# Output projection and first dense layer multiplied into one matrix on the chip, and the first gelu jobs in halves

## The edit

The ao stage is gone. Wo and w1 are loaded in f32 (w1 to the staging tile), and their product is made in four parts of 128 x 512, two plain f32 matmuls each, after the guard matmuls of attention jobs 13, 21, 29 and 45; after job 46 the new bias is made with 16 f32 matmuls of one column. ScalarE and VectorE split each part from PSUM into w1's high and low parts. Stage h now reads the attention's output, split into aT by ScalarE and GpSimd. The loads and splits of w2 wait until the staging tile is free (its high parts at jobs 56 and 57 instead of 27 and 35); the clearing of the expert rows is issued ahead of them. Three h jobs instead of two ao and two h jobs are woven into the end of the attention. The first three gelu jobs of each chunk are issued with the first half of the contraction of all three, then the second half.

```diff
-AHEAD_AT = (1, 1, 4, 6)
+AHEAD_AT = (1, 2, 4)
+FUSED_AT = (13, 21, 29, 45, 46)
-EARLY_HI, EARLY_LO = (4, 5, 19, 27, 35), (12, 12, 21)
+EARLY_HI = (56, 57)
+HALVES_FIRST = 3
...
+                    if t - 1 in FUSED_AT:
+                        yield "fuse_hi", FUSED_AT.index(t - 1)
                     if 0 <= t < n_jobs:
                         yield "guard", t
+                    if t in FUSED_AT:
+                        yield "fuse", FUSED_AT.index(t)
+                    if t - 1 in FUSED_AT:
+                        yield "fuse_lo", FUSED_AT.index(t - 1)
...
+        def fuse_tensor(pe, i, ps):
+            if i == 0:
+                pe.wait_ge(LD["ld_wo"], 16)
+                pe.wait_ge(LD["ld_w1"], 16)
+            if i < FUSED - 1:
+                rows_, _, cols_ = fused_part(i)
+                for o in range(KD):
+                    mm = nc.tensor.matmul(ps, Wo[:, o, rows_], staged[:, o, cols_], start=(o == 0), stop=(o == KD - 1))
+            else:
+                pe.wait_ge(L["cols"], 16)
+                for k in range(KW):
+                    for o in range(KD):
+                        mm = nc.tensor.matmul(ps[:, k:k + 1], staged[:, o, k * P:k * P + P], bo[:, o:o + 1],
+                                              start=(o == 0), stop=(o == KD - 1))
+            mm.then_inc(d["fuse_full"], 1)
+
+        def fuse_act(act, i, ps):
+            if i < FUSED - 1:
+                act.wait_ge(d["fuse_full"], i + 1)
+                nc.scalar.copy(w1.hi[fused_part(i)[1]], ps).then_inc(d["fuse_hi"], 1)
+
+        def fuse_vector(dve, i, ps):
+            if i < FUSED - 1:
+                dve.wait_ge(d["fuse_hi"], i + 1)
+                w = fused_part(i)[1]
+                nc.vector.tensor_tensor(w1.lo[w], ps, w1.hi[w].bitcast(F32), ALU.subtract).then_inc(d["fuse_out"], 1)
+            else:
+                dve.wait_ge(d["fuse_full"], FUSED)
+                nc.vector.tensor_tensor(b1[:, :], ps[:, 0:KW], b1_in, ALU.add).then_inc(d["fuse_out"], 1)
...
-            yield from jobs_of("ao", 0, range(KD), "act")
...
-                    if c + 1 < CHUNKS:
-                        yield from jobs_of("ao", c + 1, range(KD), "act")
...
-                if stage == "ao":
-                    weights("Wo")
+                if stage == "h":
+                    if n == 0:
+                        pe.wait_ge(d["fuse_out"], FUSED)
                     pe.wait_ge(d["at_lo"], c + 1)
                     for k in range(KD):
-                        mm = mm3(ps, parts(Wo, ALL, k, cols_), parts(cT, ALL, k, ALL), k == 0, k == KD - 1)
-                if stage == "h":
-                    weights("w1")
-                    pe.wait_ge(d["parts"], split_no["ao", c, KD - 1])
-                    for k in range(KD):
-                        mm = mm3(ps, parts(w1, ALL, k, cols_), parts(aoT, ALL, k, ALL), k == 0, k == KD - 1)
+                        mm = mm3(ps, parts(w1, ALL, k, cols_), parts(aT, ALL, k, ALL), k == 0, k == KD - 1)
...
+                if stage == "gelu" and i < HALVES_FIRST:
+                    if i == 0:
+                        weights("fc1")
+                        for k in range(KD):
+                            pe.wait_ge(d["parts"], split_no["y", c, k])
+                            for j in range(HALVES_FIRST):
+                                mm = mm3(bank(e, n + j), parts(fc1, ALL, k, slice(j * P, j * P + P)), parts(x1, ALL, k, ALL),
+                                         k == 0, k == KD - 1)
+                                if k == KD - 1:
+                                    mm.then_inc(d["a_full"], 1)
+                    continue
...
+                    load_fused(sp)
+                    clear_rows(sp)
                     load_pieces(sp, EARLY, None)
-                    clear_rows(sp)
```

More of the change, by code:

```diff
@@ L60 @@
 NUMBER = {"_pool": len(OF_POOL), "_act": len(OF_ACT), "_dve": K_SPARSE - len(OF_POOL) - len(OF_ACT)}
-AHEAD_AT = (1, 1, 4, 6)
-EARLY_HI, EARLY_LO = (4, 5, 19, 27, 35), (12, 12, 21)
+AHEAD_AT = (1, 2, 4)
+FUSED_AT = (13, 21, 29, 45, 46)
+FUSED = len(FUSED_AT)
+EARLY_HI = (56, 57)
+HALVES_FIRST = 3
 LAG = 12
@@ L175, in bass_adaln_ffn @@
             "pv_done", "ot_out", "on_full", "recip", "on_out", "at_full", "at_out")
[L177 to L183, removed]
+        way_sems = [sem(f"way{i}") for i in range(max(len(ATTENTION_SEMS), len(FEW_SEMS)))]
         def setup_dve(dve):
@@ L234, in __init__ @@
             def __init__(self, at):
-                self.s = {k: way_sem(k) for k in FEW_SEMS}
+                self.s = dict(zip(FEW_SEMS, way_sems))
                 self.identb = sb("few_identb", [P, P], BF16, at)
@@ L356, in misc_order @@
                         order.append(("qat_out", i))
+                    if what == "fuse":
+                        order.append(("fuse_out", i))
                     if what == "norm":
@@ L406, in misc @@
                     if n >= 2:
-                        pe.wait_ge(self.s[order[n - 2][0]], order[n - 2][1] + 1)
+                        before, k = order[n - 2]
+                        pe.wait_ge((d if before == "fuse_out" else self.s)[before], k + 1)
                     return self.misc_bank(name, i)
@@ L472, in tensor @@
                     u = i // JOBS
+                    if what == "fuse":
+                        fuse_tensor(pe, i, misc("fuse_out", i))
                     if what == "ahead":
@@ L617, in act @@
                         nc.scalar.copy(qa[:, :, :, 16:32], q).then_inc(self.s["q_hi"], 1)
+                    if what == "fuse_hi":
+                        fuse_act(act, i, self.misc_bank("fuse_out", i))
                     if what == "guard":
@@ L738, in vector @@
                 for what, i in self.due():
[L739 to L742, removed]
+                    if what == "fuse_lo":
+                        fuse_vector(dve, i, self.misc_bank("fuse_out", i))
                     if what == "guard":
@@ L753, in vector @@
                                                     ALU.max, negate=True).then_inc(self.s["g_max"], 1)
-                        split_lo(nc.vector, dve, [k for k, at in enumerate(EARLY_LO) if at == i])
                     if what == "weigh":
@@ L761, in vector @@
                         if i == UNITS * JOBS - 2:
-                            split_lo(nc.vector, dve, range(3, len(early)))
+                            split_lo(nc.vector, dve, EARLY)
                     if what == "norm":
@@ L780, in __init__ @@
                 self.sh = sh
-                self.s = {k: way_sem(k) for k in ATTENTION_SEMS}
+                self.s = dict(zip(ATTENTION_SEMS, way_sems))
                 self.nd = self.np = self.na = 0
@@ L1407, in __init__ @@
                 self.lo = sb(name + "_lo", [P] + shape, F32R, at)
+        aT = Split("aT", [KD, QC])
+        V = sb("V", [P, 3, QC], F32)
         cT = Split("cT", [KD, QC])
-        aoT = Split("aoT", [KD, QC])
-        V = sb("V", [P, 3, QC], F32)
         WcB = Split("WcB", [B, KW, P])
@@ L1448, in bass_adaln_ffn @@
         with ExitStack() as first_layers:
-            Wo = Split("Wo", [KD, D], first_layers)
             w1 = Split("w1", [KD, WIDTH], first_layers)
+            Wo = sb("Wo", [P, KD, D], F32, first_layers)
+            b1 = sb("b1", [P, KW], F32, first_layers)
+            sb("spare", [P, KD * D - KW], F32, first_layers)
             w2 = Split("w2", [KW, D], first_layers)
@@ L1498, in bass_adaln_ffn @@
         early, late = [], []
[L1499 to L1502, removed]
+        for h in range(2):
+            early.append(("w2", flat(w2, h * 1024, 1024), [("w2", h * 1024, 1024)]))
         for h in range(2):
@@ L1511, in bass_adaln_ffn @@
         ready_at = {name: i + 1 for i, (name, _, _) in enumerate(pieces)}
-        LD = {k: sem(k) for k in ("ld_stage0", "ld_stage1", "w_hi", "w_lo0", "w_lo1", "ld_rw", "ld_residual")}
+        LD = {k: sem(k) for k in ("ld_wo", "ld_w1", "ld_stage0", "ld_stage1", "w_hi", "w_lo0", "w_lo1", "ld_rw", "ld_residual")}
         stage_loads = [0, 0]
@@ L1520, in load_pieces @@
             for i in which:
-                if i >= 2:
+                if i < 2:
+                    sp.wait_ge(d["fuse_full"], FUSED)
+                else:
                     sp.wait_ge(LD[f"w_lo{i % 2}"], i // 2)
@@ L1549, in bass_adaln_ffn @@
         d = {k: sem(k) for k in (
-            "a_full", "a_out", "v_full", "v_out", "parts", "at_hi", "at_lo",
+            "fuse_full", "fuse_out", "fuse_hi", "a_full", "a_out", "v_full", "v_out", "parts", "at_hi", "at_lo",
             "rt_exp", "rt_sub", "rw_ready", "self_dense", "stored0", "stored1",
@@ L1560, in bass_adaln_ffn, with load_fused, fused_part @@
         VBANK = [psO[:, 0, :], psO[:, 1, :], psM[:, 0, :], psM[:, 1, :]]
-        bo, b1, b2, f1b = cols[:, 0:2], cols[:, 2:10], cols[:, 10:12], cols[:, 12:20]
+        bo, b1_in, b2, f1b = cols[:, 0:2], cols[:, 2:10], cols[:, 10:12], cols[:, 12:20]
+        def load_fused(sp):
```

(47 more changed lines are left out.)

## The computation

```python
# attention with 16 heads of 16: sparse or dense by lam, one choice per batch element
out = out.transpose(0, 2, 1, 3).reshape(Bb, Ss, Dd)
a = out @ Wo.T + bo                       # output projection, 256 -> 256
h = relu(a @ w1 + b1)                     # 256 -> 1024
x = x + h @ w2 + b2                       # 1024 -> 256
# second block
g = gelu(x @ fc1_w.T + fc1_b)             # 256 -> 1024
c = concat(g @ fc2_w.T + fc2_b, g @ experts_w[expert of the batch element].T + bias)
x = x + mixture_of_two_of_eight_experts(c)
```

## Baseline

| | before |
|---|---|
| time, median of 3 | 529.23 us |
| the profiled execution's own time | 528.2 us |
| its span | 526.2 us |
| TensorE (PE) matmuls busy | 469.9 us (89%) |
| VectorE (DVE) busy | 388.5 us (74%) |
| ScalarE (ACT) busy | 257.5 us (49%) |
| GpSimd (POOL) busy | 93.5 us (18%) |
| mean granted TensorE clock | 0.986 |

### Its profile

How to read it: one execution, slowest core, us unless ns; L and a number is a source line. 1 busy time by engine, 2 the same in 40 slices (tenths; PEclk the granted TensorE clock), 3 DMA queues, 4 the chain that set the end, 5 groups by cost and what they waited for, 6 DMA issues and landing times.

```text
span 526.2 us, 7586 instructions
## 1 busy us (share of the span) xinstructions
PE 469.9 (89%) x2479; PEld 322.2 (61%) x2479; DVE 388.5 (74%) x763; ACT 257.5 (49%) x506; POOL 93.5 (18%) x97
## 2 busy tenths in 40 slices
PE   2997979999999999897999999999999898988881
PEld 1344544444444544445888888888888687877760
DVE  4897979979997989784975687378836783633286
ACT  2015467787777776763453545263625243533300
POOL 3011010012111113000100016002500240465600
PEclk9999999999999999999999999999999999898996
DMA  7700020599600000012141301110201015353266
GB/s 232 223 0 1 0 73 9 203 329 340 209 1 0 1 1 2 0 32 67 54 99 41 121 0 61 60 41 1 83 0 41 21 65 157 101 161 112 93 200 204
DMA packets 23823, 45.25 MB, mean 86 GB/s; under 512 B 7922, under 2 KB 17522, under 8 KB 23506
## 3 DMA queue, kind: packets, MB, share of 16 engines
q1 hardware_dynamic: 21138, 37.46, 22.9%
q0 software_dynamic: 2640, 7.24, 3.8%
HBM read 35.29 MB, written 23.00 MB: 111 GB/s over the span
## 4 chain that ended last, share of the span: by engine, by line
PE 39%; DVE 6%; another core or an unknown queue 3%; ACT 2%; issue 1%; DMA 1%; SPq 0%; ACTq 0%; DVEq 0%
PE psG L1630 5%; PE psG L1632 5%; PE psG L1631 5%; PE psS L1632 4%; PE psS L1630 4%; PE psS L1631 4%; PE psO L1630 2%; PE psO L1632 2%; PE psO L1631 2%; DVE attT L1918 1%; PE psM L1630 1%; PE psM L1632 1%; PE psM L1631 1%; DMA back<-expert_results 1%
## 5 line engine op out<-in xcount | busy, mean ns | idle before, releaser
L674 ACT ACTIVATE Pr<-psS 128x512 f32<-128x512 f32 x128 | 69.7, 600 | 39.3 <-PE psS L531 38.9
L751 DVE TENSOR_REDUCE few_Qa<-psG 128x2 fp32r<-128x512 f32 x116 | 74.5, 684 | 12.3 <-PE psG L516 12.3
L759 DVE SCALAR_TENSOR_TENSOR Pr<-Pr,few_W 128x1024 f32<-128x1024 f32 x64 | 79.1, 1242 | 2.8 <-ACT Pr L674 2.6
L514 PE MATMUL psG<-few_KG,QG 128*128 128x512 f32 x116 | 53.1, 498 | 3.3 <-DVE few_Qa L751 3.1
L531 PE MATMUL psS<-few_QAT,few_KP 128*128 128x512 f32 x128 | 48.8, 454 | 4.1 <-ACT Pr L674 2.4
L1870 DVE TENSOR_TENSOR hT_lo<-V,hT_hi 128x512 fp32r<-128x512 f32 x64 | 44.3, 693 | 2.2
L516 PE MATMUL psG<-Mneg,few_identb 128*128 128x512 bf16 x116 | 45.2, 390 | 0.0
L384 POOL TENSOR_TENSOR few_Qa<-Qn,few_Qa 128x256 fp32r<-128x256 f32 x16 | 18.4, 1153 | 139.5 <-ACT few_Qa L617 139.5
L1868 DVE CAST hT_hi<-V 128x512 fp32r<-128x512 f32 x64 | 27.2, 425 | 18.3 <-ACT V L1805 11.1
L531 PEld LDWEIGHTS psS<-few_QAT,few_KP 128*128 128x128 f32 x128 | 20.8, 189 | 29.5 <-issue 25.5
L1852 POOL DMA_INDIRECT expert_results<-block_out,block_rows x31 | 30.1, 970 | 39.2 <-ACT block_out L1786 32.6
(11 more groups left out here) (299 smaller groups left out, 1152.8 us busy)
## 6 DMA issues: line engine op xcount, KB each, us to landing
expert_rows<-blank_dram SPq DMA_DIRECT2D x8, 1548.0 KB, 23.8
block_rows<-expert_rows SPq DMA_DIRECT2D x31, 129.0 KB, 2.6
back<-expert_results SPq DMA_DIRECT2D x6, 512.0 KB, 6.5
Pr<-xT_dram SPq DMA_DIRECT2D x2, 1024.0 KB, 7.0
staged<-w_dram SPq DMA_DIRECT2D x4, 512.0 KB, 4.5
x1T<-xT_dram SPq DMA_DIRECT2D x4, 512.0 KB, 4.4
staged<-ew_dram SPq DMA_DIRECT2D x4, 512.0 KB, 3.5
few_idxb<-entries_by_query SPq DMA_DIRECT2D x8, 192.0 KB, 6.6
```

What stands on the lines that cost most here:

```text
L514: nc.tensor.matmul(o, QG[:, (u // 2) % 2, st * P:st * P + P], self.KG[:, u % 2, 2 * p:2 * p + 2, :], start=True, stop=False)
L674: nc.scalar.activation(Pr[:, i % JOBS, 512 * f:512 * f + 512], psS[:, f, :], ACT.Exp, scale=SCALE).then_inc(self.s["s_exp"], 1)
L751: nc.vector.tensor_reduce(self.Qa[:, f % SLOTS, st, 2 * p:2 * p + 2, 48], self.guard_bank(i)[0][:, p, :].rearrange("p (h t) -> p h t", h=2 ...
L759: nc.vector.scalar_tensor_tensor(pr, pr, FMAX, self.W[:, r, :], ALU.min, ALU.mult).then_inc(self.s["s_prob"], 1)
```

## Expected

TensorE was taken to bound the dense layers, with VectorE and TensorE both near their limit in the attention. 529.2 - 9.3 (projection removed) + 6.3 (product and bias added) = 526.2 us, between 521.5 and 530.5 us.

## Timing with the edit

The edit cost 0.69% of the run time.

The changed kernel took 532.51 us (median of 10 runs, 530.63 to 533.61) beside 529.10 us for the kernel before, measured with it: ratio 1.0069, 95% interval 1.0051 to 1.0086. It is slower by 0.7%. One of the ten runs of the kernel before took 2081.41 us; ratio and interval leave it out. Once more, unedited, on another occasion it took 533.29 us beside 528.67 us: ratio 1.0074 (1.0046 to 1.0102).

A forecast was written before the change was run, and what follows sets the result against it.

The forecast's parts named there:

- The dense layers gain 9.3 us: Dense layers: projection removed, half jobs of nine matmuls (2.05 us) fill the wait; three transitions gain 2.4 us, the last 2.05.
- 0.31 us of waiting for x1: At three y-to-gelu transitions: 0.31 us subtracted from the 2.73 us of removed projection, leaving 2.4 us gained each.
- The four parts of the product: Attention: eight f32 matmuls, 7.4 us in four bursts of 1.8 us, mostly hidden behind VectorE's reduces; 0.7 us lost each.
- The bias burst costs 3.5 us: Attention: 32 one-column passes, each with a 0.19 us weight load; 3.5 to 6 us if loads partly overlap, 3.5 counted.
- Nothing is counted for chunk 0: Tail of the attention: chunk 0's removed projection ran where engines wait for each other anyway, so no gain was counted.
- Splits on ScalarE and VectorE change places, not amounts: Splits on ScalarE and VectorE: moved but not changed in amount; no time was given for them in the sum.
- The strongest way to the other side: Attention: TensorE has no slack, all 13 us land on the path against 9.3 gained, 533 us; slower overall had chance 0.20.

The follow-up runs named there:

- the four of one other occasion: Changed kernel, four edits, beside a kernel before of 527.45 us: no burst 1.0002; 128-column burst 1.0009; neither product nor burst 0.9943; early h jobs moved 0.9974.

## Afterwards

### Why the prediction was wrong

It forecast 526.2 us, 3.0 us faster; the kernel became 3.4 us slower. The main cause is the burst of 16 one-column bias matmuls after attention job 46, and above all the granted TensorE clock, which falls from 2.4 to 1.2 GHz at its end and stays there behind it. With that bias column repeated to 64 columns, and the rest of TensorE's work as it was, the kernel took 529.31 us where the unedited change took 533.29 us beside it, and 528.67 us was the time of the kernel before: by the ratios, the slowdown of 0.74% becomes 0.02%. That is 4.0 us; what still parts 529.3 us from the forecast is spread over several terms, of which the end of the attention is the largest in the trace with 64 columns (1.7 us).

A step below is the time by which the starts of VectorE's weighing instructions (one for each attention job) fall further behind those of the kernel before, from one job to the next.

- *The dense layers gain 9.3 us, 2.4 us at three y-to-gelu transitions and 2.05 us at the last.* This was nearly right. The four chunks, from the last h to the last c output, shortened by 2.16, 2.35, 2.25 and 2.02 us, 8.78 us. Where 0.31 us of waiting for x1 was expected beside the half jobs, the trace has 0.38 us in the first chunk and 0.30 us in the last.
- *The four parts of the product take 1.8 us each on TensorE and lose 0.7 us each.* Nearly right: a part takes 1.88 us. With neither product nor burst the kernel ran at 0.9943 of the kernel before, without the burst alone at 1.0002, so the parts cost 0.59%, about 3.1 us, against 2.8 us. In the trace of the changed kernel the steps at the parts are 3.85 us in sum.
- *The bias burst costs 3.5 us.* This is the step that failed. Its own length was forecast well (32 passes in 3.63 us, 4.08 us in a second profile where the clock fell before its end), but I priced all that comes behind it at full clock. In the first pair of traces the step at the burst is 5.2 us and in the second profile of the same kernel 6.6 us; with 64 or 128 columns in place of one it is 3.6 and 3.7 us. So 1.5 to 3.0 us of the step are the clock. A smaller part isn't the burst either: without it, 1.9 us remain, as the fourth product part and the bias stand in consecutive jobs, take both banks of one PSUM tile, and the next transposes wait 1.55 us for VectorE to empty one.
- *Nothing is counted for chunk 0, whose projection ran in the tail of the attention.* This missed too. From the last weighing to the last h output of chunk 0 the changed kernel takes 22.0 us in its first trace and 20.8 us in its second, the kernel before 19.2 us. The h job that now stands between the two halves of the last value matmuls delays the end of the attention: with it moved behind them, the output's transposes came 4.84 instead of 6.55 us after the values began. There was also half clock in the tail of all six traces with an h job at that place (3.4 to 10.2 us in sum), and none in the trace with the job moved or in the kernel before; that the h job brings the half clock there is suggested by this, not shown by itself. With the job moved, and the one-column burst left in, the stretch took 17.5 us and the kernel 526.74 us beside 527.45 us for the kernel before (0.9974, 0.9946 to 1.0003). A part of that gain is an opening at full clock on that occasion, so the tail is a second cause, some 3.3 us by the traces; no run has both remedies.
- *Splits on ScalarE and VectorE change places, not amounts.* Places matter: ScalarE's copies of w2, moved to jobs 56 and 57, hold up the exponentials behind them and stand at a step of +1.84 us, and where VectorE's split of w1's low part fell away the step is -1.13 us, the length of its slot. That these make the steps is read from the timelines; no run moved them alone.
- *The strongest way to the other side: TensorE has no slack, and all 13 us land on the path, 533 us.* The time was nearly met, but by another way, and so by luck: at full clock behind the burst (64 columns) the change comes out even with the kernel before, so what tipped it over was not the amount of work but the clock behind it.

Whole, with the burst at full clock: the attention with the first h stage ends 10.2 us later than in the kernel before (last h output of chunk 0 at 265.61 us against 255.37 us), and the four chunks take 8.9 us back (last c output 1.35 us later). So without its clock loss behind the burst the change would be no gain either, which the run with 64 columns shows by its ratio of 1.0002 (0.9986 to 1.0018).

TensorE's two levels are also what the Trainium skill describes: TensorE: Matmul & The Clock Gate, section What's actually happening, has the clock at 1.2 GHz by default and lets activity release 2.4 GHz. The traces agree on the two levels, with granted shares of 1.00 and 0.50.

What stays open: the half clock of 3.4 us in the opening (42.6 to 46.0 us in the first trace), which three of the profiles of kernels with the change have and the four of one other occasion don't. TensorE sat idle for 1.95 us ahead of it, but for 1.96 us at the same place in the kernel before, where the clock stayed at full. Beside the kernel before, the first weighing starts 0.2 to 0.7 us later in the three and 0.7 to 1.5 us earlier in the four. No run isolates it.

### What to carry to other kernels

A row of matmuls with one moving column each took about as long here as one with 128 (3.63 and 3.73 us), and what came behind it ran at half clock, so that has to go into its price; look at the granted clock after such a burst, not only at the engine's busy share. Here widening the moving operand to 64 columns cost 0.05 us on TensorE (3.68 against 3.63 us for the burst) and brought 4.0 us. When work is moved under a stage where two engines are near their limit, price each insertion by the step that it leaves in the consumer's starts, and keep it out of consecutive jobs that share a ring of two buffers and out of the chain that ends the stage.

### What the runs showed of the hardware

- 32 f32 passes of 128x128 weights took 3.63 us with one column, 3.68 us with 64 and 3.73 us with 128, all at full clock but for the last 0.1 us of the first: about 0.113 us each (3.63 / 32), so up to 128 columns the length hardly depends on the columns, as if the weight loads set the pace (each load's own record lasts 0.19 us, and they overlap). The Trainium skill (TensorE: Matmul & The Clock Gate, section LDWEIGHTS (loading the stationary operand)) gives a load as its columns divided by 1.2, in ns; from that, 107 ns is an estimate for 128 columns, and the pace in the trace agrees within 7 ns.
- The profile counts TensorE busy in 4.00 of 4.00 us around the one-column burst and the 64-column burst alike, yet the clock fell in or right behind the first, in all three profiles that have it (5.2, 6.5 and 6.6 us at that step), and in neither of the two profiles with a wider one.
- In the eight traces the clock fell to half 41 times. Ahead of these three falls TensorE had been busy for the whole 4 us; ahead of each of the other 38 it had been idle for a part of the 4 us (busy for 0.0 to 2.9 us). Idle time alone did not always bring a fall: in the opening of the kernel before the clock stayed at full behind 1.96 us of it.
